# Attention: the top-two choice of a batch in steps between the maxima, with sum, count and shares on GpSimd

**Trace summary.** One profiled execution on the slowest core, in us unless ns is written; L12 is line 12 of the kernel. 1 busy time (PEld: TensorE's weight loads), 2 busy tenths in 40 slices (PEclk: granted clock), 3 DMA queues, 4 the chain that ended last, 5 costly groups with the idle time before them and its releaser, 6 DMA issues. The chain is left out here.

```text
span 1297.3 us, 23569 instructions
## 1 busy us (share of the span) xinstructions
PE 1098.5 (85%) x8620; PEld 554.9 (43%) x8620; DVE 1030.0 (79%) x1667; ACT 903.3 (70%) x1659; POOL 470.6 (36%) x640
## 2 busy tenths in 40 slices
PE   5775999996669999999989989899999896979990
PEld 3544677774313333232323333223323233758870
DVE  5785677765989999989889998989899862857763
ACT  5664544446429888888878978788888684858870
POOL 1221455556301323214124022152024174376662
PEclk9996999997759999999989999999999897989995
DMA  8992000000841332311002000111000015568845
GB/s 298 408 408 117 1 1 0 0 1 9 300 162 39 103 124 74 118 40 27 26 10 84 26 26 2 50 63 46 12 2 2 1 68 190 199 231 283 274 148 194
DMA packets 51100, 135.19 MB, mean 104 GB/s; under 512 B 9818, under 2 KB 16242, under 8 KB 46896
## 3 DMA queue, kind: packets, MB, share of 16 engines
q1 hardware_dynamic: 31648, 74.88, 16.8%
q10 hardware_dynamic: 13328, 46.15, 9.1%
q0 software_dynamic: 6016, 12.74, 2.8%
HBM read 62.94 MB, written 72.25 MB: 104 GB/s over the span
## 5 line engine op out<-in xcount | busy, mean ns | idle before, releaser
L1799 DVE TENSOR_REDUCE halfmax<-p_m 128x2 f32<-128x1024 f32 x512 | 600.3, 1219 | 46.1 <-PE p_m L1637 41.7
L1784 ACT ACTIVATE prob<-p_s 128x512 f32<-128x512 f32 x1024 | 552.5, 595 | 118.2 <-PE p_s L1653 96.2
L1664 PE MATMUL p_out<-prob,Vs 128*32 128x256 f32 x4096 | 335.6, 400 | 24.3 <-ACT xn L1748 16.1
L1637 PE MATMUL p_m<-K,Q 48*128 48x512 bf16 x1024 | 209.7, 407 | 42.0 <-DVE halfmax L1799 32.0
L1653 PE MATMUL p_s<-Q,K 51*128 51x512 bf16 x1024 | 212.1, 389 | 1.0 <-DMA Q<-mrows 0.7
L1664 PEld LDWEIGHTS p_out<-prob,Vs 128*32 128x32 f32 x4096 | 82.3, 109 | 203.6 <-issue 118.3
L1637 PEld LDWEIGHTS p_m<-K,Q 48*128 48x128 bf16 x1024 | 49.8, 93 | 244.2 <-issue 134.8
L917 POOL TENSOR_TENSOR mid_parts<-hT,mid_parts 128x512 fp32r<-128x512 f32 x64 | 84.0, 1313 | 97.7 <-ACT mid_parts L840 97.6
L2100 POOL DMA_INDIRECT results<-scaled,index x92 | 95.0, 1032 | 41.8 <-issue 23.8
L1653 PEld LDWEIGHTS p_s<-Q,K 51*128 51x128 bf16 x1024 | 84.8, 95 | 39.9 <-ACT prob L1784 19.1
L1506 POOL TENSOR_TENSOR mparts<-top,ones 128x16 bf16<-128x16 f32 x32 | 7.7, 241 | 242.3 <-DVE top L1805 222.1
(11 more groups left out here) (428 smaller groups left out, 1768.6 us busy)
## 6 DMA issues: line engine op xcount, KB each, us to landing
slot_rows<-fill ACTq DMA_DIRECT2D x1, 33800.0 KB, 89.8
w_ring<-packed_weights SPq DMA_DIRECT2D x23, 1026.5 KB, 5.2
got<-slot_rows SPq DMA_DIRECT2D x23, 520.0 KB, 6.0
packed_weights<-parcel SPq DMA_DIRECT2D x8, 1024.0 KB, 5.0
Q<-q_parts SPq DMA_DIRECT2D x64, 96.0 KB
K<-k_parts SPq DMA_DIRECT2D x64, 96.0 KB
parcel<-in_L_ffn_W SPq DMA_DIRECT2D x16, 256.0 KB, 5.3
X<-in_L_attn_x ACTq DMA_DIRECT2D x4, 512.0 KB, 5.7
```

The costliest lines, as they stand in the source:

```text
L1637: last = nc.tensor.matmul(pair_of(("top", u, n))[:, par * GN:(par + 1) * GN], Q[rows_of, q, pair, at:at + P], K[rows_of, q, pair, kh * GN: ...
L1664: last = nc.tensor.matmul(p_out[32 * h:32 * h + 32, part * HQ:(part + 1) * HQ], Vs[:, quad(u) % 2, kt, h, :], prob[:, kt % 2, h, part * HQ ...
L1784: nc.scalar.activation(prob[:, kt % 2, h, :], score_tile(4 * kt + h)[:, :], ACT.Exp).then_inc(s_exp, 1)
L1799: nc.vector.tensor_reduce(halfmax[:, u % 2, n, :], pair_of(("top", u, n))[:, :].rearrange("p (a s) -> p a s", a=2), AX_X, ALU.max).then_in ...
```

**Old kernel.**

| what | value |
|---|---|
| time, median of 3 runs | 1303.02 us (1300.93 to 1303.48) |
| the profiled execution's own time | 1299.13 us |
| its span | 1297.3 us |
| TensorE busy | 1098.5 us (85%) |
| VectorE busy | 1030.0 us (79%), 600.3 us of it 512 maxima of 1219 ns |
| ScalarE busy | 903.3 us (70%), 552.5 us of it 1024 exponentials |
| GpSimd busy | 470.6 us (36%) |

**Computes.**

```python
# softmax attention of layer 1, for one batch of 1024 tokens
scores = jnp.einsum('bhqd,bhkd->bhqk', q, k)
attn = jax.nn.softmax(scores.astype(jnp.float32), axis=-1)
ctx = jnp.einsum('bhqk,bhkd->bhqd', attn, v)
x = x + ga * (ctx @ out_w.T + out_b)
h = _layernorm(x, axis=-1) * (1 + cb) + sb
# routing of layer 1, E = 8 experts, K = 2
P = jax.nn.softmax(jnp.einsum('bsd,de->bse', h, Wg), axis=-1)
_, topk_idx = jax.lax.top_k(P, K)
mask = jax.nn.one_hot(topk_idx, E).sum(-2)
P_topk = P * mask
P_norm = P_topk / (P_topk.sum(axis=-1, keepdims=True) + 1e-9)
```

**Change tried.** For the first three batches the work of `choose` is parted. VectorE keeps the two maxima and masks, six steps of two linked instructions (the last of one), and does one step after each of the maxima 14 and 15 of unit `u + 1` and 0 to 3 of unit `u + 2`. The sum of the eight exponentials, the count of the chosen experts, and the shares move to GpSimd (`pool_sum`, `pool_pick`, `pool_shares`); the choice is made on the exponentials without dividing them first, and the reciprocal becomes a power and two Newton steps. The ranks' product waits for GpSimd's count. The statistics are parted too, two tiles after each of the maxima 2 to 5.

```diff
 ROUTES = ("turn", "project", "features", "logits", "ranks")
 PE_PIECES = in_attention(ROUTES) + [(n, B) for n in ROUTES]
 ACT_TAKES = in_attention(("turn", "features", "logits", "ranks", "soft")) + [(n, B) for n in ("turn", "features", "soft")]
-POOL_SCALES = [(n, j) for j in range(B + 1) for n in (("gated", "norm", "xn") if j < B else ("norm", "xn"))]
+POOL_SCALES = [("gated", 0)] + [s for j in range(B - 1) for s in (("norm", j), ("xn", j), ("gated", j + 1), ("pick", j))]
+POOL_SCALES += [(n, j) for j in (B - 1, B) for n in ("norm", "xn")]
 POOL_SENDS = {j: 16 * 2 * sum(span(i)[1] for i in range(j)) for j in range(B + 2)}
-DVE_CHOICES = [(n, j) for j in range(B - 2) for n in ("residual", "spread", "shift", "pick", "index")]
-DVE_CHOICES += [(n, B - 2) for n in ("residual", "spread", "shift", "pick")]
+DVE_CHOICES = [(n, j) for j in range(B - 2) for n in ("residual", "spread", "shift", "masks", "index")]
+DVE_CHOICES += [(n, B - 2) for n in ("residual", "spread", "shift", "masks")]
 DVE_CHOICES += [("residual", B - 1), ("spread", B - 1), ("index", B - 2)] + [(n, B - 1) for n in ("shift", "pick", "index")]
 DVE_CHOICES += [(n, B) for n in ("residual", "spread", "shift", "pick", "counts", "index", "plan")]
 
         self.scr = {n: tmp(n, [P, tiles, E]) for n in ("p", "cand")}
         self.scr |= {"masks": tmp("masks", [P, 2, tiles, E]), "r": tmp("r", [P, tiles]), "values": tmp("values", [P, 2, tiles])}
         self.logit, self.rank = tmp("logit", [P, tiles, E]), tmp("rank", [P, tiles + 1, E])
+        self.total = tmp("total", [P, tiles])
         self.picked, self.column = tmp("picked", [P, tiles, E], BF16), tmp("column", [P, E])
         self.place, self.slots = tmp("place", [P, 2, tiles, E]), tmp("slots", [P, 2, tiles])
         self.index = tmp("index", [P, 2, tiles], U32)
     chain.wait()
 
 
+def pool_sum(k, chain, r):
+
+    p, scratch = r.scr["p"], r.place[:, 1]
+    chain.link(k.nc.gpsimd.tensor_tensor(scratch[:, :, 0:4], p[:, :, 0:4], p[:, :, 4:8], ALU.add))
+    chain.link(k.nc.gpsimd.tensor_tensor(scratch[:, :, 4:6], scratch[:, :, 0:2], scratch[:, :, 2:4], ALU.add))
+    chain.link(k.nc.gpsimd.tensor_tensor(r.total[:].unsqueeze(2), scratch[:, :, 4:5], scratch[:, :, 5:6], ALU.add))
+
+
+def pool_pick(k, chain, r, before, j, done):
+
+    nc, tiles, masks, scratch = k.nc, r.tiles, r.scr["masks"], r.place[:, 1]
+    n = tiles // 2
+    chain.add(nc.gpsimd.tensor_tensor(r.picked[:], masks[:, 0], masks[:, 1], ALU.add))
+    chain.link(nc.gpsimd.tensor_tensor(scratch, masks[:, 0], masks[:, 1], ALU.add))
+    chain.link(nc.gpsimd.tensor_tensor(scratch[:, 0:n], scratch[:, 0:n], scratch[:, n:], ALU.add))
+    chain.link(nc.gpsimd.tensor_tensor(scratch[:, n:n + n // 2], scratch[:, 0:n // 2], scratch[:, n // 2:n], ALU.add))
+    chain.link(nc.gpsimd.tensor_tensor(r.column[:], scratch[:, n], scratch[:, n + 1], ALU.add))
+    nc.gpsimd.tensor_tensor(before[:, (j + 1) % 2, :], before[:, j % 2, :], r.column[:], ALU.add).then_inc(done, 1)
+
+
+def pool_shares(k, chain, r, guard):
+
+    nc, tiles = k.nc, r.tiles
+    values, total, inv = r.scr["values"], r.total, r.scr["r"]
+    chain.link(nc.gpsimd.tensor_scalar(total[:], total[:], guard, None, ALU.mult))
+    chain.link(nc.gpsimd.tensor_tensor(total[:], total[:], values[:, 0, :], ALU.add))
+    chain.link(nc.gpsimd.tensor_tensor(total[:], total[:], values[:, 1, :], ALU.add))
+    chain.link(nc.gpsimd.tensor_tensor(inv[:], total[:], r.power[:], ALU.pow))
+    chain.link(nc.gpsimd.tensor_tensor(inv[:], inv[:], inv[:], ALU.mult))
+    for _ in range(2):
+        chain.link(nc.gpsimd.tensor_tensor(r.newton[:], total[:], inv[:], ALU.mult))
+        chain.link(nc.gpsimd.tensor_scalar(r.newton[:], r.newton[:], -1.0, 2.0, ALU.mult, ALU.add))
+        chain.link(nc.gpsimd.tensor_tensor(inv[:], inv[:], r.newton[:], ALU.mult))
+    chain.link(nc.gpsimd.tensor_tensor(values[:], values[:], inv[:].unsqueeze(1).broadcast_to([P, 2, tiles]), ALU.mult))
+
+
 def pool_send(k, r, rows, i, s_sent):
 
     t, c = i // 2, i % 2
         k.stats(chain, tile0 + i * GT)
         chain.wait()
     k.nc.vector.tensor_scalar(r.spread[:], k.MV[:, tile0:tile0 + r.tiles, 1], LN_EPS, None, ALU.add).then_inc(done, 1)
+
+
+def dve_best(k, chain, r, i, step, done):
+
+    nc, tiles = k.nc, r.tiles
+    p, cand, masks, values, best = (r.scr[n] for n in ("p", "cand", "masks", "values", "r"))
+
+    def wide(v):
+        return v.unsqueeze(2).broadcast_to([P, tiles, E])
+    rank = k.rank[:].unsqueeze(1).broadcast_to([P, tiles, E])
+    left = p if i == 0 else r.place[:, 0]
+    if step == 0:
+        chain.link(nc.vector.tensor_reduce(values[:, i, :], left[:], AX_X, ALU.max))
+        chain.link(nc.vector.tensor_tensor(cand[:], left[:], wide(values[:, i, :]), ALU.is_equal))
+    elif step == 1:
+        chain.link(nc.vector.tensor_tensor(cand[:], cand[:], rank, ALU.mult))
+        chain.link(nc.vector.tensor_reduce(best[:], cand[:], AX_X, ALU.max))
+    else:
+        found = nc.vector.tensor_tensor(masks[:, i], wide(best[:]), rank, ALU.is_equal)
+        if i == 1:
+            found.then_inc(done, 1)
+        else:
+            chain.link(found)
+            chain.link(nc.vector.scalar_tensor_tensor(out=r.place[:, 0], in0=masks[:, i], scalar=-4.0, in1=p[:], op0=ALU.mult, op1=ALU.add))
 
 
 def dve_pick(k, dve, chain, r, before, j, done):
                     else:
                         pool.wait_ge(s_packed, 16 * (E + 2))
                     pool_features(k, pool, chain_r, routing(j), min(j, B - 1))
+
+                def choose(j):
+                    pool.wait_ge(s_taken, count(ACT_TAKES, j, "soft"))
+                    pool_sum(k, chain_r, whole)
+                    pool.wait_ge(s_chosen, count(DVE_CHOICES, j, "masks"))
+                    pool_pick(k, chain_r, whole, before, j, s_scaled)
+                    pool.wait_ge(s_scaled, count(POOL_SCALES, j, "pick"))
+                    pool_shares(k, chain_r, whole, 1e-9)
 
                 def weigh(j):
                     pool.wait_ge(s_chosen, count(DVE_CHOICES, j, "index"))
                         parts(u + 1)
                     if u < E:
                         split_weights(u)
+                    if b >= 0 and at == 4:
+                        choose(b)
                     if b == 0 and at == 0:
                         pool.wait_ge(s_pads, 16)
                     if u == LAST + 5:
                         free(piece)
                         pe_logits(k, dst, r, w_gate).then_inc(s_piece, 1)
                     else:
-                        pe.wait_ge(s_chosen, count(DVE_CHOICES, j, "pick"))
+                        if j < B - 1:
+                            pe.wait_ge(s_scaled, count(POOL_SCALES, j, "pick"))
+                        else:
+                            pe.wait_ge(s_chosen, count(DVE_CHOICES, j, "pick"))
                         free(piece)
                         pe_ranks(k, dst, r, before, j).then_inc(s_piece, 1)
 
                         wait_pos(dve, s_sent, POOL_SENDS[j])
                     top_shift(k, chain_r, r.logit[:], s_chosen, r.scr, r.tiles)
 
+                def stats_of(j, i):
+                    tile0 = span(j)[0] + 2 * i
+                    if i == 0:
+                        dve.wait_ge(s_chosen, count(DVE_CHOICES, j, "residual"))
+                        if 0 < j:
+                            dve.wait_ge(s_scaled, count(POOL_SCALES, j - 1, "norm"))
+                    for t in range(2):
+                        chain_r.add(nc.vector.bn_stats(k.bstats[:, t, :], k.X[:, tile0 + t, :]))
+                    chain_r.wait()
+                    for t in range(2):
+                        chain_r.add(nc.vector.bn_aggr(k.MV[:, tile0 + t, :], k.bstats[:, t, :]))
+                    chain_r.wait()
+                    if i == TB // 2 - 1:
+                        all_tiles = slice(span(j)[0], span(j)[0] + TB)
+                        nc.vector.tensor_scalar(whole.spread[:], k.MV[:, all_tiles, 1], LN_EPS, None, ALU.add).then_inc(s_chosen, 1)
+
+                def choose_step(j, i):
+                    if i == 0:
+                        dve.wait_ge(s_taken, count(ACT_TAKES, j, "soft"))
+                    dve_best(k, chain_r, whole, i // 3, i % 3, s_chosen)
+
                 def choose(j):
                     r = routing(j)
                     dve.wait_ge(s_taken, count(ACT_TAKES, j, "soft"))
                                 residual(B - 1)
                             if u == LAST + 5 and n == 13:
                                 stats(B - 1)
+                            if b >= 0 and at == 4 and n >= TOPS - 2:
+                                choose_step(b, n - (TOPS - 2))
                         best(u + 1)
                     if b >= 0 and at == 5:
                         locate(b)
                             tops(u + 2, n)
                         if b >= 0 and at == 1 and n == 1:
                             residual(b)
-                    if b >= 0 and at == 1:
```

(7 more changed lines are left out.)

**Outcome.** The edit saved 0.91% of the run time.

The changed kernel takes 1291.24 us (median of 6 runs, 1287.65 to 1294.17) against 1301.97 us before on the same chip (1299.60 to 1304.02): ratio 0.9909, interval 0.9893 to 0.9924, a gain of about 11 us. The profiled execution took 1291.18 us, span 1289.4 us. VectorE is busy for 1024.5 us (before 1030.0), GpSimd for 489.5 (before 470.6), ScalarE for 903.3 as before.

What follows compares the result with a forecast made beforehand. In attention VectorE, coupled to nearly full TensorE by two banks of maxima, sets the pace. Gains of 2.23 and 2.30 us a batch make 13.6 us for three; statistics and new waits roughly cancel: 1290.5 us, range 1281 to 1300.

Steps and rivals of the forecast that it cites:

- 2.23 us of instructions taken off VectorE: In each batch's choice, sum, reciprocal and division (0.74 us) and shares and count (1.49 us) leave VectorE, which sets the pace.
- 2.30 us of idle time behind the long run: VectorE's idle time in two windows behind the choice, 0.62 and 1.68 us, with TensorE restarting slowly, should go too.
- 1 us a batch for the parted statistics: Cutting the statistics into pieces between maxima, like the choice, may bring about 1 us a batch.
- new waits: Added chained waits, and VectorE idle time other pieces cause, should cost as much as the statistics' gain or a little more.
- the two banks would mostly cover the steps left on VectorE: The 2.83 us of choice staying on VectorE, in half-microsecond steps between maxima, should be mostly covered by the two banks.
- The slower outcome that the forecast named: First step waits for routing exponentials, or GpSimd's late count stalls the ranks: 1308 us; chance of slower 0.07.

**Why the prediction was right.**

The prediction was 1290.5 us, the time is 1291.24. It added two gains for each of three batches, 2.23 us of instructions taken off VectorE and 2.30 us of idle time behind the long run, 13.6 us in all; it added 1 us a batch for the parted statistics and took off as much or a little more for new waits. That the two times lie within 0.74 us is in part luck: the forecast gain was about 12.5 us from 1303.02, the measured one about 11 from 1301.97.

- **The main cause, that the long run cost more than itself, is right and shown.** VectorE and TensorE are coupled by two banks of maxima. When VectorE spent 5.06 us on the choice, TensorE stood still for 4.15 us (first batch); behind that its granted clock was 0.50, 1.2 of 2.4 GHz, for about 6 us, and a round that feeds VectorE one maximum took 1.97 us instead of 1.13, against the 1.17 us or less that VectorE needs. With TensorE kept busy by eight spare matmuls during the run, and nothing of VectorE's work changed, the clock stayed full and the kernel took 1299.41 us against 1304.45; the pairs of units around the three choices were 2.09, 2.78 and 2.61 us shorter, 7.5 us in all, where the prediction had 2.30 each. The Trainium skill, page "TensorE: Matmul & The Clock Gate", section "Part 1: The HAM clock gate", says that a gate passes all or half of the clock, by how busy the engine has been recently. The trace agrees for the choice, with 1.00 ahead of the standstill, 0.50 behind it, and 1.00 when there is none.
- **The 2.23 us a batch of moved instructions are right in two batches of three.** With sum, division, shares and count kept on VectorE, in steps, the kernel took 1295.44 us, and its unit pairs were 2.00, 1.99 and 0.68 us longer than those of the changed kernel. In the third batch VectorE, made shorter, waits 1.8 us for TensorE against 0.6 us for maxima and residual with the instructions kept, which takes up most of the rest.
- **A third term was missing: the steps also fill short waits of VectorE.** With all instructions on VectorE, ten steps between the maxima cost less than one run with the clock kept full by spare matmuls: the pairs were 44.43 against 45.16 us for the first batch, 2.3 us over three. The small instructions themselves give little of it; linked ones start about 0.25 us apart in the run and in the steps. The maxima give more. In the kernel with the spare matmuls the eight ahead of the first run take 9.64 us, and the six behind it 6.88:

```profile
649.90 9.64 DVE L1804 TENSOR_REDUCE halfmax<-p_m 128x2 f32<-128x1024 f32 x8
...
664.52 6.88 DVE L1804 TENSOR_REDUCE halfmax<-p_m 128x2 f32<-128x1024 f32 x6
```

  At the pace of the six, eight would take about 9.1 us, so the eight lose about 0.5 us of the 0.73 in waits for the next scores too short to be listed; between steps of two no maximum waits so, and the next step starts 1.14 us after each.
- **The three parts** are 7.5 us from TensorE's half clock behind its standstill, 2.3 from the short waits, 4.7 from the moved instructions. They add up to the 14.5 us of the traces by construction, each being the difference between one kernel and the next, and the share of each depends on the order in which they are taken. With the move alone, the steps left in one run of 2.7 us, 10.3 us of the 14.5 came back and the kernel took 1293.75 us: a shorter run is a shorter standstill, but 1.79 us of it (first batch) were still followed by half the clock.
- **That the two banks would mostly cover the steps left on VectorE is only half right.** The steps do not stop TensorE for long (the longest gap between 645 and 660 us is 0.47 us), but VectorE is busy for 19.39 of the 20.17 us of a plain unit, so most of their own time is paid: two plain units take 40.34 us, the pair with the choice 42.43. Of 2.83 us that were to stay, 2.09 stayed.
- **The 1 us a batch from the statistics did not come.** With the statistics in one run again the kernel took 1291.27 us. In the first batch the run stopped TensorE for 2.09 us, and VectorE lost 0.74 us in two waits behind it; parted, these went. But four chained pairs took about 3.2 us of VectorE (584.17 to 590.84 us, less three maxima of 1.17), one run 2.71, and this ate most of it: the unit took 25.09 us instead of 25.18.
- **The new waits that the forecast took off did not come either, and so the two small terms cancelled.** The exponentials of the routing are ready at 643.00 us and the first step starts at 646.19; GpSimd's count is ready 9 us ahead of its use. The slower outcome that the forecast named, a wait of the first step or a late count, shows in no unit of a choice.

The traces give 14.5 us for the choices and the measured times about 11. Single executions of one kernel differ by 4 to 7 us (changed kernel: 1287.65 to 1294.17). In the two profiled ones the first unit of attention ends 3.2 us later after the change, and the part behind its last maxima is 2.1 us longer. Over six kernels that are alike there (these two and four variants of them), the first of these lies between 367.6 and 372.4 us and the second between 244.5 and 246.7, with the kernel before the lowest in both, so this is taken as scatter. That it is scatter was not shown by itself.

**What to carry to other kernels.**

When two engines feed each other through two buffers, price a run of small instructions on the one by what the other does behind it: look at the granted clock and the round time in the windows after the run, not only at the run's own length. If the run cannot be parted, give the engine that would stand still spare work that ends in time; if it can, put its instructions between the steady ones, two or three at a time, and move what another engine can do with several microseconds to spare. Parting pays only where the pieces cost the first engine no more than the run did. Eleven instructions of the choice did better in steps than in a run of 2.7 us, by 0.6 to 2.4 us a batch; the statistics, also a run of 2.7 us, took about 3.2 us in four pieces and came out the same either way.

**What the runs showed of the hardware that had not been expected.**

A standstill of about two microseconds was followed by half the clock, and what followed differed within one execution. In the kernel with the choice moved but in one run, TensorE stood still for 1.79 us in the first batch and 2.03 in the second; the clock fell only 1.7 and 1.1 us after TensorE had started again, and stayed at half for about 3 and 6.5 us. The same instructions thus took 43.67 and 44.84 us. The Trainium skill, page "TensorE: Matmul & The Clock Gate", section "Part 1: The HAM clock gate", calls the time to the full clock variable from run to run; the trace shows it varying within a single run, about 3 against 6.5 us. Timeline of TensorE in that kernel, first the end of the first batch's pause and then the second's:

```profile
660.91 0.39 PE L1709 MATMUL p_m<-K,Q 48*128 48x512 bf16 x2 [1.79 <-DVE halfmax L1874]
...
662.60 1.08 PE L1736 MATMUL p_out<-prob,Vs 128*32 128x256 f32 x8
...
666.27 0.64 PE L1736 MATMUL p_out<-prob,Vs 128*32 128x256 f32 x8
```

```profile
835.55 0.39 PE L1709 MATMUL p_m<-K,Q 48*128 48x512 bf16 x2 [2.03 <-DVE halfmax L1874]
...
836.68 0.61 PE L1709 MATMUL p_m<-K,Q 48*128 48x512 bf16 x2
...
843.78 0.64 PE L1736 MATMUL p_out<-prob,Vs 128*32 128x256 f32 x8
```

Nor did the length of the standstill decide whether the clock fell. In the kernel before, the one run of the statistics stopped TensorE for 2.09 us in the first batch and again in the second:

```profile
590.66 0.39 PE L1637 MATMUL p_m<-K,Q 48*128 48x512 bf16 x2 [2.09 <-DVE halfmax L1799]
...
770.27 0.39 PE L1637 MATMUL p_m<-K,Q 48*128 48x512 bf16 x2 [2.09 <-DVE halfmax L1799]
```

The first of these two units had a clock of 0.93 and took 25.18 us, the second 1.00 and 24.16 us. In the changed kernel the parted statistics leave standstills of at most 0.92 us in the first batch, and the clock stayed full; in the second batch, with none above 0.76 us, it fell to 0.50 from about 767 to 772 us, and the unit took 26.79 us instead of 25.09. Windows of the second batch's unit, before and after:

```profile
754.01:778.17 24.16, 21.33 (x217) 7.92 (x216) 22.56 (x38) 18.16 (x35) 8.09 (x23) 1.00 0.10 35
752.33:779.12 26.79, 23.99 (x217) 7.67 (x216) 23.44 (x37) 18.21 (x35) 8.06 (x23) 0.87 0.10 31
```

What decides between the two was not found.
